# The order of two indices in a head's products: (j, i) becomes (i, j), and the sum over i reads with a stride

## What was changed

The inner index of the 64 values becomes j, and i the outer one. In the products, k is then repeated along the inner index and v read in order, the other way round than before; in the gating q is repeated along the inner index. `tensor_reduce` sums over the last index of what it is given, so it is given a view of `qy` with i last: its neighbouring reads are 8 values of 4 bytes apart, where they were next to each other. No instruction is added or taken away, and no size changes; PE, ACT and POOL take the columns in whatever order they lie.

```diff
-        kv_buf = [region(R1 + 2048 * i, 2048).rearrange("p (t j i) -> p t j i", t=TILES, i=NJ) for i in range(2)]
+        kv_buf = [region(R1 + 2048 * i, 2048).rearrange("p (t i j) -> p t i j", t=TILES, i=NJ) for i in range(2)]
...
-        qy = [region(T0 + 512 * g, 512).rearrange("p (t j i) -> p t j i", t=2 * B, i=NJ) for g in range(4)]
+        qy = [region(T0 + 512 * g, 512).rearrange("p (t i j) -> p t i j", t=2 * B, i=NJ) for g in range(4)]
...
-                    k_i = qkv[:, tiles, bass.ds(h * NJ + 2 * D, NJ)].unsqueeze(2).to_broadcast([P, 8, NJ, NJ])
-                    v_j = qkv[:, tiles, bass.ds(h * NJ + D, NJ)].unsqueeze(3).to_broadcast([P, 8, NJ, NJ])
+                    k_i = qkv[:, tiles, bass.ds(h * NJ + 2 * D, NJ)].unsqueeze(3).to_broadcast([P, 8, NJ, NJ])
+                    v_j = qkv[:, tiles, bass.ds(h * NJ + D, NJ)].unsqueeze(2).to_broadcast([P, 8, NJ, NJ])
                     tt(kv_buf[s][:, tiles], k_i, v_j, ALU.mult).then_inc(kv_ready, 1)
...
-                    q_i = qkv[:, tiles, bass.ds(h * NJ, NJ)].unsqueeze(2).to_broadcast([P, 8, NJ, NJ])
+                    q_i = qkv[:, tiles, bass.ds(h * NJ, NJ)].unsqueeze(3).to_broadcast([P, 8, NJ, NJ])
                     dve.wait_ge(mix_psum, 4 * h + g + 6)
-                    tt(qy[g], ps[:, 4 * s + g].rearrange("p (t j i) -> p t j i", t=8, i=NJ), q_i,
+                    tt(qy[g], ps[:, 4 * s + g].rearrange("p (t i j) -> p t i j", t=8, i=NJ), q_i,
                        ALU.mult).then_inc(mix_read, 1)
...
                     nc.vector.tensor_reduce(qkv[:, tiles, bass.ds(h * NJ, NJ)],
-                                            qy[g], AX.X, ALU.add)
+                                            qy[g].rearrange("p t i j -> p t j i"), AX.X, ALU.add)
```

## What the kernel has to compute

```python
kq = k.reshape(b, h, nh, l).transpose(0, 2, 1, 3)[:, :, None]   # (b, i, 1, head, l)
vv = v.reshape(b, h, nh, l).transpose(0, 2, 1, 3)[:, None]      # (b, 1, j, head, l)
kv = kq * vv
kern_f = jnp.fft.rfft(ssm_kernel, n=n, axis=-1)
y = jnp.fft.irfft(jnp.fft.rfft(kv, n=n, axis=-1) * kern_f, n=n, axis=-1)[..., :l]
y = y + kv * D[:, None]
y = (q5 * y).sum(axis=1)                                         # over i
```

## Baseline

| What | Value |
|---|---|
| Time, median of 3 runs | 1280.7 us |
| Profiled execution, time | 1280.7 us |
| Profiled execution, span of the instructions | 1278.5 us |
| PE busy | 1115.3 us (87%) |
| DVE busy | 833.8 us (65%) |
| POOL busy | 725.7 us (57%) |
| ACT busy | 406.6 us (32%) |
| Share of the mixer's matrix multiplications (L1319) in the chain that ended last | 26% |

### One profiled run, no edit

The page is one execution under the profiler, slowest core; times in us unless marked ns, Lnnn a source line. Parts: engine busy times, 40 slices in busy tenths (PEclk is TensorE's granted clock), DMA queues, the critical chain, the costliest instruction groups (busy, mean ns, idle before and its releaser), DMA issues.

```text
span 1278.5 us, 16336 instructions
## 1 busy us (share of the span) xinstructions
PE 1115.3 (87%) x5424; PEld 919.4 (72%) x5424; DVE 833.8 (65%) x1466; ACT 406.6 (32%) x728; POOL 725.7 (57%) x500
## 2 busy tenths in 40 slices
PE   6999696569999999999897125999999999999996
PEld 4886232228888888888786115898988989898986
DVE  3663996927999999999469776544444454444443
ACT  3321121122333333332265000253444444443432
POOL 2230999927767777766544105266656656565632
PEclk9999897879999999999987555899999999999999
DMA  7100010243311001110434101265455354433322
GB/s 255 62 1 1 1 33 11 56 133 107 96 34 38 31 31 31 31 31 10 131 119 148 68 0 50 53 201 129 106 111 139 56 136 78 120 79 56 77 46 25
DMA packets 69357, 93.29 MB, mean 73 GB/s; under 512 B 5652, under 2 KB 57620, under 8 KB 69320
## 3 DMA queue, kind: packets, MB, share of 16 engines
q1 hardware_dynamic: 51304, 60.96, 15.2%
q0 software_dynamic: 18016, 31.86, 13.0%
HBM read 65.29 MB, written 23.31 MB: 69 GB/s over the span
## 4 chain that ended last, share of the span: by engine, by line
PE 76%; DVE 11%; POOL 7%; issue 3%; ACT 2%; DMA 1%; SPq 0%; DVEq 0%; POOLq 0%; ACTq 0%
PE ps L1319 26%; PE ps L1441 18%; PE ps L1457 11%; PE ps L1458 6%; PE ps L1241 4%; PE ps L1287 2%; PE ps L1276 2%; DVE qkv L820 1%; PE ps L1423 1%; DVE arena L1063 1%; PE ps L1343 1%; DVE arena L820 1%; POOL arena L401 1%; PE ps L1403 1%; POOL arena L357 1%
## 5 line engine op out<-in xcount | busy, mean ns | idle before, releaser
L1441 PE MATMUL ps<-arena_rounded,w_high 128*128 128x384 f32 (+1 forms) x768 | 212.1, 357 | 2.1 <-DVE arena_rounded L820 2.1
L571 POOL TENSOR_TENSOR kv_low<-arena,kv_high 128x512 fp32r<-128x512 f32 x128 | 186.0, 1482 | 38.7 <-ACT kv_high L652 38.7
L1319 PE MATMUL ps<-kv_high,toep_high 128*128 128x512 f32 (+1 forms) x512 | 194.0, 379 | 11.3 <-POOL kv_low L571 11.3
L1319 PE MATMUL ps<-kv_low,toep_high 128*128 128x512 f32 (+1 forms) x512 | 194.0, 379 | 0.0
L1319 PE MATMUL ps<-kv_high,toep_low 128*128 128x512 f32 (+1 forms) x512 | 193.3, 377 | 0.0
L621 POOL DMA_INDIRECT out<-arena x80 | 126.4, 1580 | 101.9 <-DVE arena L820 94.5
L1172 DVE SCALAR_TENSOR_TENSOR hidden_low<-ps,hidden_high 128x384 fp32r<-128x384 f32 (+1 forms) x192 | 115.5, 602 | 101.3 <-ACT hidden_high L789 100.9
L820 DVE TENSOR_TENSOR arena<-qkv 128x512 f32 (+1 forms) x128 | 136.7, 1126 | 22.6 <-SPq L334 22.6
L1441 PEld LDWEIGHTS ps<-arena_rounded,w_high 128*128 128x128 f32 x768 | 141.3, 191 | 13.3 <-issue 2.5
L789 ACT ACTIVATE hidden_high<-ps 128x384 fp32r<-128x384 f32 (+1 forms) x192 | 101.2, 527 | 128.0 <-PE ps L1441 128.0
L610 POOL DMA_INDIRECT qkv<-row_scratch,arena x80 | 82.6, 1033 | 98.2 <-DVE arena L1134 72.3
(11 more groups left out here) (192 smaller groups left out, 2071.4 us busy)
## 6 DMA issues: line engine op xcount, KB each, us to landing
arena<-ssm_scratch SPq DMA_DIRECT2D x32, 320.0 KB, 3.1
arena<-in_u SPq DMA_DIRECT2D x8, 1024.0 KB, 6.3
qkv<-in_w SPq DMA_DIRECT2D x16, 512.0 KB, 5.1
qkv<-in_w SPq DMA_DIRECT2D x8, 1024.0 KB, 8.8
row_scratch<-qkv SPq DMA_DIRECT2D x4, 1056.0 KB, 5.5
qkv<-arena SPq DMA_DIRECT2D x16, 256.0 KB, 3.4
row_scratch<-arena SPq DMA_DIRECT2D x4, 1024.0 KB, 6.2
out<-qkv SPq DMA_DIRECT2D x4, 1024.0 KB, 8.9
```

What stands on the lines that cost most here:

```text
L571: nc.gpsimd.tensor_tensor(kv_parts[s][1][:, quarter], kv_flat[s][:, quarter], kv_parts[s][0][:, quarter].bitcast(F32), ALU.subtract).then_ ...
L1319: last = mm(ps[:, 4 * s + g, (lo - 2 * g) * B * 64:BANK], toep_parts[s][a][:, o * P:(o + 1) * P], kv_parts[s][x][:, src], start=n == 0 and ...
L1441: last = mm(ps[:, f % 4, 0:width], w1_parts[q][a][:, dc * F + f * P:dc * F + (f + 1) * P], xeT_parts[x][dc][:, 0:width], start=dc == 0 and ...
```

## Expected

The prediction took TensorE (PE) as the bound, busy for all 10.30 us of a head against VectorE's (DVE's) 9.45 us. Its terms summed to 0 us over the stage, giving 1280.7 us, with a range from 1277 to 1319 us.

## Measured

The edit cost 1.7% of the run time.

The kernel after the change takes 1300.72 us (median of 6 runs), against 1280.37 us before (6 runs): it is slower by 20.4 us. The ratio of the fast runs, 23 of them of the kernel after and without one of the kernel before at 1668.57 us, is 1.0168, 95% interval 1.0151 to 1.0184.

The account below looks back on a forecast made before the run.

Parts of the forecast that it names:

- That the sum would stay near 686 ns: VectorE's sum over i, now reading 32 bytes apart, was expected to keep about its 686 ns.
- a copy out of PSUM: The copy at L1097, 128 elements in 286 ns; against L1147, 0.95 ns per further element, taken as the ordinary pace.
- That VectorE had 0.85 us a head to lose: VectorE, busy 9.45 of 10.30 us a head, could lose 0.85 us before TensorE waits for it.
- That the products would stay at 1126 ns: VectorE's four products a head only swap operand roles, so each was left at 1126 ns.
- The other side that was named: Strided SBUF reads cost a second cycle: 0.49 us a sum, about 1315 us; chance 0.31 for slower by over 2%.
- the sum of the forecast itself: The forecast's total change over the stage: 0 us.
- That TensorE (PE) set the pace before, and a faster VectorE would gain nothing: In the changed stretch TensorE is busy all 10.30 us a head, so any VectorE gain is worth nothing.

## Review

### Why the prediction was wrong

The main cause: VectorE's sum over i reads its 512 values from SBUF with 32 bytes between neighbours, and takes 1141 ns instead of 686 ns. VectorE then needs 11.07 us for a head, more than the 10.28 us in which TensorE did one, and TensorE has to wait. With this strided read alone put into the old kernel, the time went up by 1.76% (1.59 to 1.93%), as much as the whole change did (1.68%, 1.51 to 1.84%). With the products in the new order, but the indices turned back by the multiplication with q as it reads PSUM, so that the sum reads in order, the ratio was 0.9997.

**That the sum would stay near 686 ns: the step that failed.** It was read from a copy out of PSUM, priced at 0.95 ns for each further element. The forecast put that copy's neighbours 32 values apart; by its source line (`"p (e b q) -> p q b e"`, with 4 b and 4 q) they are 16 values, 64 bytes, apart, which leaves the argument as it was. For reads of PSUM it held: a gating (the multiplication with q) that reads PSUM with 32 bytes between neighbours took 683 ns, the same as in order. But the sum reads SBUF, and none of the rows used shows VectorE reading SBUF that way. For the sum the distance decides: in the old kernel it took 686 ns with neighbours 8 bytes apart, 1070 ns at 16 and 1145 ns at 32. The price of a strided copy out of PSUM did not carry over to a sum out of SBUF; whether the memory or the kind of instruction makes the difference, no run separates. The Trainium skill, "SBUF — State Buffer", section "Door 1: The DMA port swizzle", says that SBUF is read in lines of 16 bytes and that at least two accesses have to fall into a line for full bandwidth. The runs agree: 8 bytes apart two values share a line (686 ns), 16 bytes apart each stands alone (1070 ns). Where the same paragraph of the Trainium skill says that 4 fp32 values can be strided over for free, the run at 16 bytes differs (1070 against 686 ns), and the measurement decides.

**That VectorE had 0.85 us a head to lose.** It had 0.35 us. The forecast took all that was not busy in 10.30 us as slack, but 4 x 0.15 us of it are waits of VectorE for its own gating result, which are there in every head whatever TensorE does. What counts as slack is the time that ends with TensorE: one wait a head, 0.26 us of idle time and 0.09 us of overlap between instructions that the wait prevents.

**That the products would stay at 1126 ns.** The new order indeed costs nothing (1128 ns in the new order with a sum in order), and the gating kept its time as well (681 against 683 ns). But 1126 ns was not the cost of the pattern: an undisturbed product takes 680 ns, and two of the four in a head were held up by GpSimd's subtractions, at 1.37 and 1.78 us. As VectorE slowed, the GpSimd subtraction of the Toeplitz matrix fell ahead of the products and no longer met the first of them; the four together took 3.51 instead of 4.21 us. With GpSimd also kept away from the fourth, by a later start of its subtractions, the changed kernel took 1278.4 us with sums of 1160 ns. The Trainium skill, "SBUF — State Buffer", section "Who interferes with whom", says that a VectorE instruction with two SBUF inputs contends with a GpSimd instruction that reads SBUF. The trace agrees: the products (two SBUF inputs) stretch to 1.37 and 1.78 us beside GpSimd's subtractions, and the gating (one input from PSUM) keeps its 0.68 us beside them.

**The other side that was named.** A second cycle for each strided read, 0.49 us a sum, about 1315 us. A dearer strided read from SBUF that makes VectorE the bound is what came about, and 0.46 us a sum is near the size. That it is a second cycle is not shown: 0.46 us over 512 elements is 0.89 ns each, 0.75 ns for a sum that runs while the other engines are idle (1069 ns), and nothing 8 bytes apart. Its total was too high because two errors stood against each other: the slack was 0.35 instead of 0.85 us, which makes it worse, and the products gave 0.70 us back, which can only be seen by looking at them one by one. That leaves 0.79 us a head instead of 1.1, and 20.4 us in all. The stated range holds the measured 1300.7 us because it took in this slower case; the sum of the forecast itself came to no loss at all.

**That TensorE (PE) set the pace before, and a faster VectorE would gain nothing.** This held: with the products shortened from 1126 to 869 ns in the old kernel, the time was 1280.03 us, and VectorE waited 50.7 instead of 18.1 us for TensorE. That VectorE would first fill its waits, and only then make TensorE wait, was in the forecast too; how long these waits were was not.

### What to carry to other kernels

When the order of indices has to be turned between two steps, try to turn it in a step that reads PSUM, or keep neighbouring reads from SBUF within 8 bytes of one another: here the multiplication out of PSUM took the turn for nothing, while a distance of 16 or 32 bytes made the sum out of SBUF 56 to 66% longer. Take the slack of an engine from the waits that end with the bounding engine, not from its idle share. Before a mean duration is used as a price, look at its instructions one by one: two durations in one group, here 0.68 and 1.78 us, told of a collision, and the collision went when the other engine was started later.

### What the runs showed that was not expected

A later start of GpSimd's subtractions removed the whole loss of 20 us from the changed kernel (1278.4 us). GpSimd, far from being the bound (7.4 of 10.3 us busy), had cost VectorE about 1.8 us in each head of the kernel before, in two collisions of 0.69 and 1.10 us beyond the 0.68 us of a product; there it cost no time, as TensorE set the pace.

And the price of the stride comes in a step: nothing from 4 to 8 bytes, 384 ns from 8 to 16, and only 75 ns more from 16 to 32. Of these 75 ns little is left when the sum runs alone: with TensorE, ScalarE and GpSimd idle, it took 1056 ns at 16 bytes and 1069 ns at 32, and at 32 bytes 1121 to 1150 ns beside matrix multiplications. A sum that reads in order kept its 685 to 690 ns beside the same work.
